# A gated cross-attention layer: mask and maxima in one product, values projected later

### Which function is being tuned?

```python
q = split_heads(layernorm(x) @ Wq + bq)
k = split_heads(ctx @ Wk + bk)
v = split_heads(ctx @ Wv + bv)
scores = einsum('bhqd,bhkd->bhqk', q, k) / sqrt(16)
scores = where(mask, -1e15, scores)
attn = softmax(scores, axis=-1)
x = x + tanh(g_xattn) * (einsum('bhqk,bhkd->bhqd', attn, v) merged @ Wo + bo)
# feed-forward: 3 of 8 zones for each batch, by a router on the mean row
y = layernorm(x)
top_w, top_i = the 3 largest of softmax(tanh(y.mean(1) @ W1 + b1) @ W2 + b2), normalised
z = y + sum over the 3 zones of top_w * (gelu(y @ Wa[e]) @ Wb[e])
x = x + tanh(g_ffn) * z
```

### Which lines change?

- One product a tile now adds the mask and takes off the maxima: its 115 rows are the 112 rows of the mask and 3 rows of ones, against the identity repeated four times and three rows with the parts of the maxima (`rq`). The four products with `pick` are gone.
- The parts of the maxima come to those three rows by one on-chip transfer for each half batch (`move_max`), from `ms` to `rq`.
- The maxima have a floor (`FLOOR`), and the values get one more row, which carries the mean of the values with a tiny weight; the sum of the context's columns is taken by the copies `cx_copy`.
- Values are projected in slots 2 and 3 of the batch before their own, instead of slot 0 before their use; `ctxT` has two buffers, one of them in the weights' last zone, where `k_hl` and `q_hl` now lie too.
- All row maxima of a batch are taken in the batch before, two pairs of heads a slot.
- Queries are written to DRAM in 2 transfers instead of 4, with the columns of Wq put in another order; the order of the transfers on SyncE is changed.

```diff
     every = (
-        (("V0", n), ("XT", m), ("V1", n), ("MX1", b), ("CX0", m), ("CX1", m)),
-        (("Q", m), ("OT", o), ("K0", m), ("K1", m), ("X2T", b - 2)),
-        (("ON", o),),
-        (("MX0", n), ("OP", o)),
+        (("MX1", b), ("CX0", m), ("CX1", m), ("XT", m), ("OT", o), ("K0", m)),
+        (("K1", m), ("Q", m), ("X2T", b - 2)),
+        (("MX0", n), ("V0", n), ("ON", o)),
+        (("V1", n), ("OP", o)),
     )
...
+        guest = wb[:, (NZ - 1) * 4 * CHUNK:NZ * 4 * CHUNK]
+        n_ctx, n_k = 2 * DT * (SK + 1), DT * 2 * SK
+        ctxTs = [ctxT[:], guest[:, 0:n_ctx].bitcast(F32).rearrange("p (a f) -> p a f", a=DT)]
+        k_hl = guest[:, n_ctx:n_ctx + n_k].rearrange("p (t a f) -> p t a f", t=DT, a=2)
+        q_hl = guest[:, n_ctx + n_k:n_ctx + n_k + DT * 2 * SQ].rearrange("p (t a f) -> p t a f", t=DT, a=2)
+        wq_in = wa[:, NZ * 4 * CHUNK - 2 * DT * D:NZ * 4 * CHUNK].bitcast(F32).rearrange("p (t n) -> p t n", t=DT)
+        wq_p = wqkvo[:, 0, :, :].rearrange("p k (t i j) -> p (k t) i j", t=DT, i=HD)
...
-                        for t in range(DT):
-                            sp.dma_start(q_scr[b, t, a, :, :, :].rearrange("i j f -> j i f"),
-                                         q_hl[:, t, a, :]).then_inc(s["q_written"], 16)
+                        sp.dma_start(q_scr[b, :, a, :, :, :].rearrange("t i j f -> (i j) t f"),
+                                     q_hl[:, :, a, :]).then_inc(s["q_written"], 16)
...
+            def move_max(b, h):
+
+                if there(b):
+                    sp.wait_ge(s["ms_done"], 2 * b + h + 1)
+                    need(sp, s["pe_st"], tile(b - 1, 2 * h + 2, 0))
+                    sp.dma_start(rq[SQ:KQ, h, :, :, :].rearrange("c j g q -> c (j g q)"),
+                                 ms[:, h, :, :].rearrange("r g q -> r (g q)")).then_inc(rq_in[h], 16)
...
                 n, m, o = b + 1, b + 2, b - 1
+                read_k(n, 1)
                 read_q(n, 1)
-                read_k(n, 1)
+                move_max(b, 1)
                 load_xr(o)
+                load_ctx(m + 1)
+                load_x(m + 1)
                 load_mask(m)
-                load_x(m + 1)
-
-                load_ctx(m + 1)
-                write_q(m)
-                store_r(b - 2)
-
                 write_k(m, 0)
                 write_k(m, 1)
-                store_x2(b - 2)
+                write_q(m)
+                move_max(n, 0)
...
+                read_k(m, 0)
                 read_q(m, 0)
-                read_k(m, 0)
+                store_r(b - 2)
+                store_x2(b - 2)
...
-            chain.link(g.tensor_copy(ident_b[:, :], ident[0:SQ, 0:SQ]))
+            g.tensor_copy(rq[0:SQ, :, :, :, :].rearrange("p h j g f -> p (h j g) f"),
+                          bass.AP(ident, 0, [[128, SQ], [0, 16], [1, SQ]])).then_inc(s["rq_ready"], 1)
             chain.link(g.memset(one[:, :], 1.0))
-            chain.link(g.memset(ms[:].rearrange("p a f -> p (a f)"), 0.0))
-            chain.link(g.memset(pick[:].rearrange("p a f -> p (a f)"), 0.0))
-            for c in range(3):
-                ins = g.affine_select(out=pick[:, :, :], in_=pick[:, :, :], compare_op=ALU.not_equal, fill=1.0,
-                                      base=-4 * c, pattern=[[-1, 4], [0, 128]], channel_multiplier=1)
-                if c < 2:
-                    chain.link(ins)
-            ins.then_inc(s["pick_ready"], 1)
+            chain.link(g.memset(vsc[:, :], 1.0))
+            g.affine_select(out=vsc[:, :], in_=vsc[:, :], compare_op=ALU.not_equal, fill=TINY,
+                            base=-CK, pattern=[[0, 1]], channel_multiplier=1).then_inc(s["ones_ready"], 1)
+            pool.wait_ge(s["zeroed"], 5)
+            sums = vp[:, :, KC - 1, :, HD]
+            g.affine_select(out=sums, in_=sums, compare_op=ALU.not_equal, fill=SK * TINY,
+                            base=-CK, pattern=[[0, 2], [0, NH]], channel_multiplier=1).then_inc(s["ones_ready"], 1)
...
+                    c, n, rows_ = ((0, 2, CK), (2, 1, CK + 1))[half_]
                     at = (b % 2) * (KC * NH * VC) + c * (NH * VC)
-                    a.activation(bass.AP(vp, at, [[2 * KC * NH * VC, CK], [VC, n * NH], [1, HD]]),
-                                 spare_bank(name)[0:CK, 0:n * D].rearrange("p (h i) -> p h i", i=HD), ACT.Copy).then_inc(s["v_done"], 1)
+                    if b == 0:
+                        act.wait_ge(s["ones_ready"], 2)
+                    a.activation(bass.AP(vp, at, [[2 * KC * NH * VC, rows_], [VC, n * NH], [1, HD]]),
+                                 spare_bank(name)[0:rows_, 0:n * D].rearrange("p (h i) -> p h i", i=HD), ACT.Copy,
+                                 scale=vsc[0:rows_, :]).then_inc(s["v_done"], 1)
...
-                    need(act, s["pe_st"], tile(b - 1, 2 * h + 2, 0))
-                    a.activation(ms[0:12, 2 * h:2 * h + 2, :].rearrange("r c q -> r (c q)"),
+                    need(act, rq_in[h], 16 * b)
+                    a.activation(ms[:, h, :, :].rearrange("r g q -> r (g q)"),
                                  spare_bank(name).bitcast(BF16)[0:12, 0:2 * SQ], ACT.Copy).then_inc(s["ms_done"], 1)
...
+                    if k == NPART - PARTS // 2:
+                        full(act, ("V1", B - 1))
+                        act.wait_ge(k_written[0], 16 * B)
+                        act.wait_ge(k_written[1], 16 * B)
+                        act.wait_ge(s["q_written"], 32 * B)
...
                 n, m, o = b + 1, b + 2, b - 1
                 exp_tile(b, 0, 0)
                 exp_tile(b, 0, 1)
+                max_copy(b, 1)
+                cx_copy(m)
                 o_copy(o)
                 exp_tile(b, 0, 2)
-                mask_bias(n)
-                v_copy(n, 0)
                 xt_copy(m)
-                v_copy(n, 1)
-                max_copy(b, 1)
-                cx_copy(m)
...
                 exp_tile(b, 2, 0)
                 exp_tile(b, 2, 1)
+                max_copy(n, 0)
                 exp_tile(b, 2, 2)
                 x2_hi(b - 2)
+                v_copy(n, 0)
                 ot_copy(o)
...
-                max_copy(n, 0)
+                mask_bias(m)
+                v_copy(n, 1)
...
+                    if p % HP == 0 and b > 0:
+                        full(dve, ("MX%d" % (p // HP), b - 1))
                     for e in range(2):
                         dve.wait_ge(s["pe_s1"], s1_no(b, p, e) + 1)
-                        v.tensor_tensor_reduce(out=bank[0:SQ, e, 0:SK], in0=bank[0:SQ, e, 0:SK], in1=maskb[:, b % 2, 0:SK],
-                                               scale=-1.0, scalar=3.0e38, op0=ALU.add, op1=ALU.min,
-                                               accum_out=peaks[:, p // 2, TOP[b % 2], p % 2 * 2 + e:p % 2 * 2 + e + 1]).then_inc(s["dve_max"], 1)
+                        v.tensor_tensor_reduce(out=bank[0:SQ, e, 0:SK], in0=bank[0:SQ, e, 0:SK], in1=maskb[0:SQ, b % 2, 0:SK],
+                                               scale=-1.0, scalar=FLOOR, op0=ALU.add, op1=ALU.min,
+                                               accum_out=peaks[:, p // 2, TOP, p % 2 * 2 + e:p % 2 * 2 + e + 1]).then_inc(s["dve_max"], 1)
...
+                    v.tensor_tensor_reduce(out=ctxTs[b % 2][:, 1, 0:SK], in0=src, in1=bass.AP(half, 0, [[1, 128], [0, SK]]), scale=-2.0, scalar=0.0, op0=ALU.mult, op1=ALU.add,
+                                           accum_out=ctxTs[b % 2][:, 1, SK:SK + 1]).then_inc(s["cx1_done"], 1)
...
                 n, m, o = b + 1, b + 2, b - 1
-                row_max(b, 6)
-                row_max(b, 7)
-                split_max(b, 1)
+                row_max(n, 0)
                 cx_copy(m)
+                row_max(n, 1)
                 if b == B - 1:
                     route_logits(0)
 
-                row_max(n, 0)
-                row_max(n, 1)
+                row_max(n, 2)
+                o_rows(o)
                 if b == -2:
                     dve.wait_ge(s["wq_scaled"], 2)
-                q_lo(m)
-                o_rows(o)
-                if b == -2:
                     dve.wait_ge(s["bk_loaded"], 16)
                 k_lo(m, 0)
+                row_max(n, 3)
+                split_max(n, 0)
+                k_lo(m, 1)
+                q_lo(m)
                 result(b - 2)
-                k_lo(m, 1)
                 if b == B - 1:
                     route_top(0)
 
-                row_max(n, 2)
-                row_max(n, 3)
-                split_max(n, 0)
+                row_max(n, 4)
+                row_max(n, 5)
                 x2_lo(b - 2)
                 ln1_stats(m + 1)
 
-                row_max(n, 4)
-                row_max(n, 5)
+                row_max(n, 6)
+                row_max(n, 7)
+                split_max(n, 1)
...
                     need(pe, s["act_exp"], t - len(ST_BANKS) + 1)
                     o = bank[:, ST_BANKS[t % len(ST_BANKS)], 0:QUAD]
                     w = 128 if c < KC - 1 else CK
```

(115 more changed lines are left out.)

30 lines of the change are left out of this document (14 added, 16 removed).

### What did one profiled run look like?

How to read it: one execution, slowest core, us unless ns; L and a number is a source line. 1 busy time by engine, 2 the same in 40 slices (tenths; PEclk the granted TensorE clock), 3 DMA queues, 4 the chain that set the end, 5 groups by cost and what they waited for, 6 DMA issues and landing times.

```text
span 366.7 us, 10035 instructions
## 1 busy us (share of the span) xinstructions
PE 321.9 (88%) x3732; PEld 269.1 (73%) x3732; DVE 202.9 (55%) x607; ACT 194.7 (53%) x398; POOL 159.4 (43%) x219
## 2 busy tenths in 40 slices
PE   1766899799799998999999878579889999999996
PEld 1543576576576776767777556479889999999996
DVE  4335457367267477575675944266555555455452
ACT  3244366565565765665667567344446545554442
POOL 4863866458559569576598868200100000000000
PEclk9958699999899999999999999699999999999999
DMA  8956847748547658556376414010101011011000
GB/s 176 271 142 179 213 124 193 158 129 212 134 132 188 163 133 238 165 154 184 83 198 168 146 54 118 17 39 2 45 22 39 6 37 39 4 39 35 7 14 13
DMA packets 32927, 40.47 MB, mean 110 GB/s; under 512 B 9993, under 2 KB 26689, under 8 KB 32881
## 3 DMA queue, kind: packets, MB, share of 16 engines
q1 hardware_dynamic: 26176, 22.07, 23.4%
q0 software_dynamic: 4784, 16.98, 16.4%
q10 hardware_dynamic: 1920, 0.79, 0.9%
HBM read 33.09 MB, written 6.74 MB: 109 GB/s over the span
## 4 chain that ended last, share of the span: by engine, by line
PE 65%; POOL 9%; DMA 7%; DVE 7%; issue 5%; ACT 4%; DVEq 1%; SPq 0%; ACTq 0%; POOLq 0%
PE bank L1182 15%; PE bank L1201 15%; PE bank L1031 6%; PE bank L1039 5%; PE bank L979 4%; POOL wa L447 4%; PE bank L989 4%; DMA stage<-in_L_ffn_Wa 3%; PE bank L1013 3%; PE bank L999 3%; PE bank L993 3%; PE bank L1056 2%; DMA stage<-in_L_ffn_Wb 2%; DVE bank L741 2%; POOL stage L442 2%
## 5 line engine op out<-in xcount | busy, mean ns | idle before, releaser
L741 DVE CUSTOM_DVE_ANT_0 bank<-bank,maskb 112x375 f32<-112x375 f32 x128 | 67.7, 568 | 37.5 <-PE bank L979 37.2
L1182 PE MATMUL bank<-ctxT,wqkvo 128*128 128x112 f16 x960 | 61.4, 216 | 10.5 <-DVE qbd L909 10.5
L1182 PEld LDWEIGHTS bank<-ctxT,wqkvo 128*128 128x128 f16 x960 | 59.0, 100 | 12.1 <-issue 11.8
L1201 PE MATMUL bank<-wb,stage 128*112 x576 | 66.8, 273 | 0.0
L1201 PEld LDWEIGHTS bank<-wb,stage 128*112 128x112 f16 x576 | 62.3, 130 | 0.2
L529 ACT ACTIVATE pT<-bank 125x448 f32<-125x448 f32 x96 | 48.9, 540 | 19.5 <-PE bank L999 19.3
L706 ACT ACTIVATE kst<-bank 128x448 f32<-128x448 f32 x48 | 25.7, 535 | 57.4 <-PE bank L1182 57.4
L447 POOL TENSOR_TENSOR wa<-stage,wa 128x512 f16<-128x512 f32 x32 | 36.7, 1158 | 23.8 <-ACT wa L628 23.6
L908 DVE COPY wqkvo<-wa 128x3072 f16 x24 | 23.2, 966 | 43.1 <-PE bank L1182 38.3
L442 POOL TENSOR_SCALAR stage<-stage 128x512 f32<-128x512 f32 x64 | 39.3, 625 | 15.5 <-DMA stage<-in_L_ffn_Wa 9.2
L979 PE MATMUL bank<-kst,qbd 128*112 128x375 f16 x128 | 36.6, 349 | 10.6 <-DVE peaks L741 7.0
(11 more groups left out here) (115 smaller groups left out, 467.4 us busy)
## 6 DMA issues: line engine op xcount, KB each, us to landing
stage<-in_L_ffn_Wa POOLq DMA_DIRECT2D x16, 512.0 KB, 5.1
stage<-in_L_ffn_Wb POOLq DMA_DIRECT2D x16, 512.0 KB, 4.9
kst<-k_scr SPq DMA_DIRECT2D x64, 93.8 KB, 3.9
k_scr<-k_hl SPq DMA_DIRECT2D x16, 187.5 KB
ctx_s<-in_ctx SPq DMA_DIRECT2D x8, 336.0 KB
qbd<-q_scr SPq DMA_DIRECT2D x32, 56.0 KB, 3.2
xa<-in_x SPq DMA_DIRECT2D x8, 112.0 KB, 2.3
q_scr<-q_hl SPq DMA_DIRECT2D x32, 28.0 KB
```

Source lines behind the costliest of these rows:

```text
L741: v.tensor_tensor_reduce(out=bank[0:SQ, e, 0:SK], in0=bank[0:SQ, e, 0:SK], in1=maskb[:, b % 2, 0:SK], scale=-1.0, scalar=3.0e38, op0=ALU.a ...
L1182: ins = T.matmul(o, first(ws, t, f), x2b[:, b % 2, (xs * DT + t) * SQ:(xs * DT + t + 1) * SQ], start=(t == 0 and xs == 0 and ws == 0), sto ...
L1201: ins = T.matmul(o, hT[:, u % 2, hs * FT * SQ + f * SQ:hs * FT * SQ + (f + 1) * SQ], wb[:, bass.ds(e * (4 * CHUNK) + ws * (2 * CHUNK) + f ...
```

### How long did it take before?

| | |
|---|---|
| median of 3 runs | 368.74 us (366.77 to 369.14) |
| the profiled execution's own time | 368.46 us |
| its span in the trace | 366.7 us |
| TensorE (PE) busy | 321.9 us, 88% |
| VectorE (DVE) busy | 202.9 us, 55% |
| ScalarE (ACT) busy | 194.7 us, 53% |
| GpSimd (POOL) busy | 159.4 us, 43% |
| mean granted TensorE clock | 0.963 |
| chain that ended last: PE, POOL, DMA, DVE | 65%, 9%, 7%, 7% |

### What did the forecast say?

The prediction took TensorE to bound mid-attention. Gains of 4.8 us (first four batches), 7.2 (batches 4 to 6), 0.5 (last) and 1.5 (evener spread) made 14 us: 368.7 - 14 = 354.7 us, predicted as 354.5 us, range 347 to 363 us.

### Faster or slower?

Change in run time: -6.5%.

The kernel takes 344.35 us (median of 4 runs, 344.10 to 345.14) against 368.8 us before (366.77 to 369.14). The ratio is 0.935, with a 95% interval of 0.931 to 0.939: 24 us, or 6.5%, faster. A ratio is taken from the executions in the faster of two states that the chip shows, so it can differ by some tenths of a per cent from the quotient of the two medians. The forecast was 354.5 us with a range of 347 to 363 us, so the gain was about 10 us larger than forecast and the time lies under the range. The profiled execution took 344.57 us; its span is 342.5 us.

What follows compares the result with a forecast made beforehand.

Steps and rivals of the forecast that it cites:

- TensorE sets the pace in the middle of attention: In mid-attention, 120 to 150 us, TensorE is busy 28.45 of 30 us and bounds the batch, which takes 24.6 us.
- The price of the four products: In every attention tile, the four removed products hold TensorE 0.20 us: 2.4 us a batch, 19.2 us in all.
- An evener spread may give 1.5 us: In attention, spreading maxima and values more evenly over the slots may give 1.5 us.
- the chain through the weights' loads: In the first batches, the chain runs through feed-forward weight loads (7.54 us for one), so only half the gain counts.
- the first four batches: First four attention batches: half of the products' time is gained, 4 x 1.2 = 4.8 us.
- the next three: Attention batches 4 to 6: all of the products' time is gained, 7.2 us.
- the last one: Last attention batch: no projections, and GpSimd's last splits end the stage, so 0.5 us is gained.
- The transfer of the maxima: In attention, the transfer has about a slot (6 us) to land, so it was expected to be hidden.
- the values' later place: In attention, projecting the values later was expected to be hidden, with no effect on the time.

### Why the prediction missed

**What decided.** The main cause of the gain is the new order of the work. With the whole change in place, but TensorE given its old amount of work back by zero products, the kernel took 352.73 us against 368.1 us: 15.4 us of gain without any shorter work. The old order had a wait where one batch meets the next, at the third tile of the new batch, 0.6 to 2.6 us in six of the eight batches: TensorE waited for ScalarE's exponential, ScalarE for a layer norm's scale, and GpSimd computed that scale behind two parts of the feed-forward weights, in three of these batches after waiting 0.7 to 1.3 us for their load. In attention TensorE waited 8.2 us for exponentials in the old order and 0.6 us in the new one with the same amount of work. Moving the scale ahead of the weight parts in the old kernel, and nothing else, gave 358.08 us against 369.54 us.

**"TensorE sets the pace in the middle of attention": this step failed.** It was read from TensorE being busy 28.45 of 30 us. The kernel before with only the four products of every tile left out took 366.71 us against 368.1 us in the same rounds, by the ratio of 0.9935 a gain of about 2.4 us, where the forecast had 12.5 us for these products. TensorE did not set the pace alone; its batch stretched to the length that the wait at its end gave it, and waits of about 1.1 us a batch were counted as busy. A part of the missing gain is the clock: without the four products three stretches of attention, 3.4 us each, ran at 1.2 GHz, and one did before.

**The price of the four products: right for TensorE, too high for the kernel.** 0.20 us a tile and 19.2 us in all is the time that they held TensorE. In the new order they are worth 8.4 us (352.73 against 344.35 us), in the old order about 2.4 us, and in the old order with the scale moved 6.2 us (358.08 against 351.9 us). The forecast counted 12.5 us for them.

**"An evener spread may give 1.5 us": the term that was most mis-sized.** The new order gave 15.4 us. The forecast named the chain through the weights' loads and took it as a brake on the gain; it was the largest thing that the change could loosen. The chain that ended last showed what it hung on already before the change: behind the load of 7.54 us come two weight parts, then the scale of 112 values (0.55 and 0.20 us), then the exponential and TensorE's tile. The forecast did not follow it that far.

**The batches.** The forecast gave the first four batches 4.8 us, the next three 7.2 us and the last one 0.5 us. They gave 15.9, 7.3 and 1.8 us. The middle figure agrees by chance: it was meant as products alone, and with TensorE's work unchanged the new order had already made those three batches 3.4 us shorter (65.6 against 68.9 us). The largest single piece, 7.0 us of the third batch (28.0 to 21.0 us), holds a wait of 2.54 us at its start, and then 3.41 us in which the granted clock was at its lower level, 1.2 GHz: in the chain of waits eight value products took 3.11 us there and 1.73 us in the next batch.

**What was hidden as expected.** The transfer of the maxima stayed off the path as forecast: the chain that ended last has no such transfer in it, only ScalarE's copies ahead of it, 0.2 to 0.3 us each in four batches.

**What was not.** The forecast put the values' later place at nothing, and it is not: with the values put back into slot 0 the changed kernel took 366.95 us. The way there is another one than in the old order. The row scores now start a slot earlier, and the values' products cover the trip of keys and queries through DRAM (TensorE waited 15.8 us for it without them, 5.4 us with them). The scale moved first did not help that kernel (369.74 us). No run shortened the trip itself, so this way is argued from the waits and not shown.

**What stays open.** Which part of the new order loosened the wait at the batch's end was not isolated: in the third batch the trace shows ScalarE waiting 1.5 instead of 3.8 us for the scale, and transposes that stand ahead of the third tile, but no run has only one of them. Nor does this wait account for all of the order's gain: with the scale moved, the old kernel was still 5.4 us slower than the new order with TensorE's old work (358.08 against 352.73 us, not in the same rounds). The traces point to row scores that wait for VectorE in the old order's last slot (two products in 0.87 us instead of 0.48 us), but no run removes only that. No run moved the scale in the changed kernel itself. The two transfers of the queries instead of four were not tried alone.

### What carries over to other kernels?

A busy share near 95% does not prove that an engine sets the pace: take its work away in one run, and if the time stays, follow the longest wait at the stage's seam back through every engine to the first thing that was late. In programs with fixed order on each engine, look for tiny results that others wait for (here 112 values) standing behind large work that nobody waits for, and put them first. When two changes come together, try each with the other's work kept: here the same products, 19.2 us of TensorE's time, were worth 2.4, 6.2 or 8.4 us, by what stood around it.

### What had not been expected of the hardware

Three windows of the kernel before: start:end and length in us, then the busy us of TensorE, its weight loads, VectorE, ScalarE and GpSimd, with instructions in brackets, then the granted clock as a share of 2.4 GHz, the DMA share and GB/s:

```profile
63.52:89.17 25.65, 22.84 (x248) 17.15 (x247) 14.32 (x54) 16.02 (x35) 15.95 (x21) 1.00 0.69 159
89.17:94.75 5.58, 3.04 (x49) 2.37 (x48) 2.37 (x9) 1.80 (x5) 4.05 (x7) 1.00 0.90 225
94.75:98.16 3.41, 3.41 (x12) 2.76 (x10) 1.78 (x8) 1.07 (x3) 2.17 (x5) 0.50 0.58 169
```

An instruction inside the first window, with TensorE's idle time before it in brackets:

```profile
68.58 0.40 PE L989 MATMUL bank<-ident_b,maskb 112*125 112x448 bf16 x1 [2.59 <-ACT pT L529]
```

TensorE's granted clock fell to 1.2 GHz inside attention, at 94.75 us for 3.41 us, soon after the idle gap of 2.54 us, although TensorE had been busy 22.8 of the 25.7 us of the batch before. So a gap can cost its own length and then a stretch at half clock. The gap alone does not decide it: one of 2.59 us a batch earlier, at 68.58 us, was followed by no fall, and in the changed kernel, with a gap of 2.66 us that ended at 44.92 us, the clock stayed at 2.4 GHz from 29.7 to 207 us. What else decides it these runs do not show. With the values back in slot 0, where TensorE waited seven times for queries, the mean granted clock was 0.948, against 0.975 in the changed kernel.
